# Cross attention with one ring of four PSUM banks, a later output projection and two value projections moved into the batch

## Chip, cores and metric

One core of a Trainium2 chip runs the whole program. The metric is the device time of one execution in microseconds, taken as the median of several runs. Engines by name: TensorE (PE, weight loads PEld), VectorE (DVE), ScalarE (ACT), GpSimd (POOL), SyncE (SP, here the queue of transfers).

## The reference, cut to what matters

A decoder layer over x of 16 batches of 256 tokens, 512 wide, in fp32: a self attention, a cross attention and a layer of eight experts of which each batch uses two, each added to its input and normalised. The change concerns the cross attention:

```python
q = (query @ Wq).reshape(Bq, Sq, 16, 64).transpose(0, 2, 1, 3)   # k, v from the context alike
scores = jnp.einsum('bhqd,bhkd->bhqk', q, k) / jnp.sqrt(jnp.float32(64))
scores = jnp.where(jnp.abs(idx[:, None] - idx[None, :]) > 128, -jnp.inf, scores)
out = jnp.einsum('bhqk,bhkd->bhqd', jax.nn.softmax(scores, axis=-1), v)
x = _layernorm(x + out.transpose(0, 2, 1, 3).reshape(Bq, Sq, 1024) @ Wo)
```

## The kernel before

Three stages run one behind the other: self attention, cross attention (names with c_), experts. To keep fp32 exactness with fp32r matmuls each operand is split: a high part, which ScalarE copies out of PSUM, and a low part, which VectorE makes by subtracting the high part from the same bank. A product is then three matmuls (`product3`, lines 48 to 50).

The cross attention takes the 16 batches one after the other, and each batch in eight pairs of heads. Its steps, written as (kind, number) in orders by hand, one order for each engine, are:

- S m: the scores of pair m on TensorE into two banks of their own; VectorE takes the maxima, ScalarE the exponentials with their sums, and GpSimd normalises the probabilities, first head j = 0, then j = 1 (`normalise`, lines 958 and 961).
- T m j: four transposes of the probabilities (line 1131), copied by ScalarE (c_pTh) and split by VectorE (c_pTl).
- V m: probabilities times values, eight matmuls (1140, 1141); ScalarE copies the low half (c_low_o), VectorE adds (c_o), ScalarE copies the high part (c_oTh), GpSimd makes the low part (c_oTl, `output_low`). All of that but c_oTl is one step "out" on ScalarE and VectorE.
- y m: the output projection of pair m, six matmuls, summed over the pairs in two banks (c_Y).
- prj m: queries and keys of pair m, 24 matmuls (c_F); nprj 0 is that of the next batch.
- nx 0 to 3: the next batch's input and context, transposed (1167); nv 0 to 3: the next batch's values, twelve matmuls each into c_v; nS 0: the next batch's first scores.
- end: VectorE adds c_Y to acc and takes mean and variance; GpSimd then makes rstd (lines 979, 981); norm: VectorE normalises acc, SyncE stores it as x2; xt 0 and 1: TensorE transposes it, for the experts and the pooled sum (c_pooled); SyncE stores that and loads acc anew.

Every engine works off its order strictly, and waits by semaphores. The eight PSUM banks are S 2, T 2 (shared in turn by T, xt, nx and nv), F 1, O 1 (V) and Y 2. A step that uses a T bank waits until VectorE has released the use two earlier. The order of a batch on TensorE ends with T 7, nprj 0, V 7, nv 0, y 6, nv 1, nv 2, nS 0, y 7, nv 3; the next batch begins with prj 1, xt 0, T 0.

Of the kernel before, what the change touches and what calls it, by code (L numbers as in the profile page):

```python
# [19 lines left out]
P = 128  # L20
# [4 lines left out]
ALU = mybir.AluOpType  # L25
# [679 lines left out]
PE2 += [("nprj", 0), ("V", 7), ("nv", 0), ("y", 6), ("nv", 1), ("nv", 2), ("nS", 0), ("y", 7), ("nv", 3)]  # L705
FIRST_PE2 = [("nx", j) for j in range(4)] + [("nprj", 0), ("nv", 0), ("nv", 1), ("nv", 2), ("nS", 0), ("nv", 3)]
LAST_PE2 = [st for st in PE2 if st[0] not in ("nx", "nprj", "nv", "nS")] + [("lxt", 0), ("lxt", 1)]


def pair_act(m):  # L710

    steps = [("S", m)] if m else []
    steps += [("prj", m + 1)] if m + 1 < PAIRS else []
    steps += [("xt", m)] if m < 2 else []
    steps += [("out", m - 1)] if m else []
    steps += {PAIRS - 2: [("nx", 0)], PAIRS - 1: [("nx", 2), ("nx", 3)]}.get(m, [])
    steps += [("T", m, 0), ("T", m, 1)]
    return steps + ([("nx", 1)] if m == PAIRS - 2 else [])
# [23 lines left out]
LAST_DVE2 = [st for st in DVE2 if st[0] not in ("nx", "nprj", "nv", "nS")] + [("lnorm", 0), ("lxt", 0), ("lxt", 1)]  # L742

RING2 = ("T", "xt", "lxt", "nx", "nv")
FIRST_USES = 8
BODY_USES = 2 * PAIRS + 10


class Turns:
# [3 lines left out]
    def __init__(self, base):  # L753
        self.base, self.n = base, 0

    def next(self, step):

        if step[0] not in RING2:
            return None, None
        self.n += 1  # L760
        return (self.n - 1) % 2, self.base + self.n


def turns_to(order, step):
    return sum(st[0] in RING2 for st in order[:order.index(step) + 1])


def cross_attention(nc, x1, context, weights, x2, x2T, pooled_out, raw, w_in):
# [4 lines left out]
    with ExitStack() as ctx:  # L773
# [6 lines left out]
        def banks(name, n):  # L780
# [135 lines left out]
        def _(sp):  # L916
            sp.sem_inc(s["outT_done"], 16)

            def batch(b, more):
                if more:  # L920
                    if isinstance(b, int) and b == 0:
                        sp.wait_ge(s["t_ready"], turns_to(FIRST_PE2, ("nx", 3)))
                    else:
                        sp.wait_ge(s["t_ready"], FIRST_USES + BODY_USES * (b - 1) + turns_to(PE2, ("nx", 3)))
                    load_inputs(sp, b + 1)
                store(b - 1)
                store_transposed(b, FIRST_USES + BODY_USES * b + turns_to(ACT2, ("xt", 1)))
# [16 lines left out]
            store_transposed(B, FIRST_USES + BODY_USES * (B - 1) + turns_to(LAST_ACT2, ("lxt", 1)))  # L944
            sp.wait_ge(s["t_dve"], 2 + FIRST_USES + BODY_USES * (B - 1) + 2 * PAIRS + 4)
# [6 lines left out]
        def _(pool):  # L952
            pool.sem_inc(s["rstd_ready"], 1)

# [27 lines left out]

        @block.scalar
        def _(act):
            def body(b, order, ring, first):
                for step in order:
                    kind, i = step[:2]
                    bank, use = ring.next(step)
# [8 lines left out]
                    elif kind == "T":  # L997
                        j = step[2]
                        act.wait_ge(s["t_ready"], use)
                        act.activation(pTh[j][:, :, :], T_ps[bank][:, :], ACT.Copy).then_inc(s["t_hi"], 1)  # L1000
                    elif kind in ("prj", "nprj"):
                        act.wait_ge(s["f_ready"], pair_count(b, step))
                        act.activation(qkh[i % 2][:, :, :], F_ps[:, :], ACT.Copy).then_inc(s["f_hi"], 1)
                    elif kind == "out":

                        act.wait_ge(s["pv_done"], PAIRS * b + i + 1)
                        for j in range(2):
                            last = act.activation(low_o[high_rows[j], :], O_ps[high_rows[1 - j], j * L:(j + 1) * L], ACT.Copy)
                        last.then_inc(s["low_ready"], 1)
                        act.wait_ge(s["o_sum"], PAIRS * b + i + 2)  # L1010
                        act.activation(oTh[i % 2][:, :], o[i % 2][:, :], ACT.Copy).then_inc(s["o_hi"], 1)
                    elif kind == "nx":
                        act.wait_ge(s["t_ready"], use)
                        act.activation(inTh[:, i // 2, 2 * (i % 2):2 * (i % 2) + 2, :], T_ps[bank][:, :], ACT.Copy).then_inc(s["t_hi"], 1)
                    elif kind == "nv":
                        act.wait_ge(s["t_ready"], use)
                        act.activation(v[i // 2][:, 4 * (i % 2):4 * (i % 2) + 4, 0:4:3, :], T_ps[bank][:, :]
                                       .rearrange("p (m j d) -> p m j d", j=2, d=D2), ACT.Copy).then_inc(s["t_hi"], 1)
                    elif kind in ("xt", "lxt"):
                        act.wait_ge(s["outT_done"], 16 * (b + (kind == "lxt") + 1))  # L1020
                        act.wait_ge(s["t_ready"], use)
                        act.activation(outT[:, 2 * i:2 * i + 2, :], T_ps[bank][:, :], ACT.Copy).then_inc(s["t_hi"], 1)

            body(-1, FIRST_ACT2, Turns(0), True)
            with act.Fori(0, B - 1) as b:
                body(b, ACT2, turns(b), False)
            body(B - 1, LAST_ACT2, turns(B - 1), False)

        @block.vector
        def _(dve):  # L1030
# [702 lines left out]
```

## Time and profile before

| | us |
|---|---|
| median of three runs (3790.05 to 3799.07) | 3791.0 |
| the profiled execution | 3787.7 |
| its span, first to last instruction | 3785.9 |
| TensorE busy in the span | 3521.3 (93%) |
| VectorE, ScalarE, GpSimd busy | 1793.8, 1573.5, 1242.3 |

Busy times are of one profiled execution. In the views below a line such as L1131 is one of the kernel, an operation is written out<-in, xN counts the instructions merged in one row, and square brackets hold the idle time ahead of it on its engine and what ended that. The clock of TensorE is given as a share of 2.4 GHz.

### The profile page before, as it was taken

To read this page: it belongs to the slowest core of one execution; us is meant where nothing else is said; L and a number is where in the kernel's file an instruction comes from. 1 tells how busy PE (TensorE), PEld (TensorE's weight loads), DVE (VectorE), ACT (ScalarE), POOL (GpSimd) and SP (SyncE) were. 2 spreads that over 40 slices of the span, in tenths; PEclk is the share of its full clock that TensorE was granted. 3 is DMA by queue.
4 is the path that set the end of the run, shared out by engine and by line. 5 is a ranking of instruction groups with operands and counts; after the bars stand their busy time and mean duration, and the time that the engine had idled before them with its cause. 6 is when DMAs were issued, how large, how long until landed. Compare 5 with 4: busy or idle time off the path is not lost. (4 is left out here: it accounts for less than half of the span.)

```text
span 3785.9 us, 70048 instructions
## 1 busy us (share of the span) xinstructions
PE 3521.3 (93%) x24247; PEld 3102.0 (82%) x24247; DVE 1793.8 (47%) x3006; ACT 1573.5 (42%) x3695; POOL 1242.3 (33%) x1751
## 2 busy tenths in 40 slices
PE   7999999996899999899999986999999999999998
PEld 5888888885787788787888775989999888988987
DVE  5566667665455555555555554242223344243241
ACT  2444444344445555555555553242223344243241
POOL 4445545452334444433344330222111111111122
PEclk8899999997999999999999998999999999999999
DMA  2010000003100100010100003131113134133231
GB/s 80 23 33 25 25 33 33 28 22 128 40 28 33 39 28 28 28 39 33 39 28 28 28 17 130 55 138 58 53 53 138 50 140 143 67 121 138 83 111 42
DMA packets 97817, 225.76 MB, mean 60 GB/s; under 512 B 7792, under 2 KB 8048, under 8 KB 97776
## 3 DMA queue, kind: packets, MB, share of 16 engines
q1 hardware_dynamic: 83952, 174.89, 13.2%
q0 software_dynamic: 13824, 50.34, 3.7%
q8 instruction: 24, 0.39, 0.0%
q14 instruction: 17, 0.14, 0.0%
HBM read 165.40 MB, written 59.80 MB: 59 GB/s over the span
## 5 line engine op out<-in xcount | busy, mean ns | idle before, releaser
L48 PE MATMUL e_H<-e_xh,e_w1h 128*128 128x256 f32 x2048 | 582.9, 285 | 25.7 <-DVE e_xl L1604 13.0
L1516 ACT ACTIVATE e_hf<-e_H,e_b1cur 128x256 f32<-128x256 f32 x512 | 214.5, 471 | 905.5 <-PE e_H L50 904.9
L50 PE MATMUL e_H<-e_xh,e_w1l 128*128 128x256 f32 x2048 | 582.5, 284 | 0.0
L49 PE MATMUL e_H<-e_xl,e_w1h 128*128 128x256 f32 x2048 | 582.5, 284 | 0.0
L1579 DVE TENSOR_TENSOR e_hl<-e_hf,e_hh 128x512 fp32r<-128x512 f32 x256 | 165.7, 689 | 836.6 <-ACT e_hh L1522 836.6
L48 PEld LDWEIGHTS e_H<-e_xh,e_w1h 128*128 128x128 f32 x2048 | 395.6, 193 | 33.6 <-issue 15.9
L48 PE MATMUL e_Y<-e_w2h,e_hh 128*128 128x512 f32 x1024 | 400.4, 391 | 3.8 <-DVE e_hl L1579 3.2
L49 PE MATMUL e_Y<-e_w2l,e_hh 128*128 128x512 f32 x1024 | 400.1, 391 | 0.0
L49 PEld LDWEIGHTS e_H<-e_xl,e_w1h 128*128 128x128 f32 x2048 | 395.8, 193 | 4.6
L50 PE MATMUL e_Y<-e_w2h,e_hl 128*128 128x512 f32 x1024 | 398.5, 389 | 0.0
L50 PEld LDWEIGHTS e_H<-e_xh,e_w1l 128*128 128x128 f32 x2048 | 395.5, 193 | 0.0
L958 POOL TENSOR_TENSOR c_rsum<-c_sums,c_minus 128x2 f32<-128x2 f32 x256 | 180.4, 705 | 393.9 <-ACT c_probs L994 393.9
L994 ACT ACTIVATE c_probs<-c_S,c_negmax 128x256 f32<-128x256 f32 x512 | 235.5, 473 | 168.3 <-DVE c_negmax L1043 168.3
L48 PE MATMUL c_F<-c_inTh,c_wh 128*128 128x256 f32 x1024 | 299.3, 292 | 1.4 <-DVE c_inTl L1063 1.4
L50 PE MATMUL c_F<-c_inTh,c_wl 128*128 128x256 f32 x1024 | 290.3, 284 | 0.0
L49 PE MATMUL c_F<-c_inTl,c_wh 128*128 128x256 f32 x1024 | 290.2, 283 | 0.0
L1131 PE MATMUL c_T<-c_ident,c_probs 128*128 128x128 f32 x1024 | 163.2, 284 | 105.5 <-DVE c_inTl L1063 57.4
L961 POOL TENSOR_SCALAR c_probs<-c_probs,c_rsum 128x256 f32<-128x256 f32 x512 | 239.7, 481 | 52.7 <-POOL c_rsum L958 52.7
L1131 PEld LDWEIGHTS c_T<-c_ident,c_probs 128*128 128x128 f32 x1024 | 115.2, 142 | 150.5 <-POOL c_probs L961 87.0
L1477 POOL DMA_DIRECT2D x<-e_acc x32 | 23.7, 740 | 646.0 <-DVE e_mv L1624 646.0
L449 ACT ACTIVATE a_probs<-a_S,a_negmax 128x128 f32<-128x128 f32 (+1 forms) x512 | 166.3, 440 | 165.6 <-DVE a_negmax L527 165.6
L48 PEld LDWEIGHTS e_Y<-e_w2h,e_hh 128*128 128x128 f32 x1024 | 192.8, 188 | 41.0 <-DVE e_hl L1579 3.4
(219 smaller groups left out, 8758.1 us busy)
## 6 DMA issues: line engine op xcount, KB each, us to landing
e_raw<-in_L_ffn_W_dram SPq DMA_DIRECT2D x64, 1024.0 KB, 7.7
e_xraw<-x2T SPq DMA_DIRECT2D x32, 512.0 KB, 3.3
e_acc<-x POOLq DMA_DIRECT2D x32, 512.0 KB, 4.2
x<-e_acc POOLq DMA_DIRECT2D x32, 512.0 KB, 3.1
out_dram<-e_res POOLq DMA_DIRECT2D x32, 512.0 KB, 3.2
a_xs<-in_x_dram SPq DMA_DIRECT2D x17, 512.0 KB, 3.5
x<-c_acc SPq DMA_DIRECT2D x17, 512.0 KB, 2.8
x2T<-c_outT SPq DMA_DIRECT2D x17, 512.0 KB, 2.9
```

The lines of the kernel that those rows point to most:

```text
L48: pe.matmul(out, sh, mh, start=first, stop=False)
L49: pe.matmul(out, sh, ml, start=False, stop=False)
L50: return pe.matmul(out, sl, mh, start=False, stop=last)
L449: last = act.activation(probs[:, j, S_COL[t]], S_ps[:, j, S_COL[t]], ACT.Exp, bias=negmax[:, t, j:j + 1])
L958: pool.tensor_tensor(rsum[:, j, :], sums[:, j, :], minus[:, :], ALU.pow).then_inc(s["own_pool"], 1)
L961: last = pool.tensor_scalar(probs[j][:, t, :], probs[j][:, t, :], rsum[:, j, t:t + 1], 1.0, ALU.mult, ALU.mult)
L994: last = act.activation(probs[j][:, t, :], S_ps[j][:, t * L:(t + 1) * L], ACT.Exp, bias=negmax[:, j, t:t + 1], accum_out=sums[:, j, t:t + 1])
L1131: last = pe.transpose(T_ps[bank][:, a * L + t * P:a * L + (t + 1) * P], probs[j][:, t, a * P:(a + 1) * P], ident[:, :])
L1477: pool.dma_start(x2[b + 1].rearrange("(t p) d -> p t d", p=P), acc[:, :, :]).then_inc(s["acc_done"], 16)
L1516: last = act.activation(hf[j][:, a, :], H_ps[2 * (c % 2) + j][:, a * L:(a + 1) * L], ACT.Gelu, bias=b1cur[:, FT * c + 2 * j + a:FT * c + 2 ...
L1579: dve.tensor_tensor(hl[c % 2][:, 2 * j:2 * j + 2, :], hf[j][:, :, :], fp(hh[c % 2][:, 2 * j:2 * j + 2, :]), ALU.subtract).then_inc(s["h_lo ...
```

## The change

Only the cross attention is edited. The banks T, F and O become one ring of four (c_R), which T, prj, V, nv, nx and xt use in TensorE's order; a use waits until VectorE has released the use four earlier, and xt counts as two uses. VectorE's releases are counted by one semaphore. The steps move: nv 1 and nv 3 become v 1 and v 3 of the batch itself, at pairs 1 and 2; xt goes to pairs 3 and 4; all four nx to pair 7; y m - 2 becomes y m - 3, with two of them in pair 7. On ScalarE the copy of the high part of the output leaves "out" and comes as "outhi" behind T. On GpSimd the rstd of a batch is made behind the first pair's normalisation of the next; VectorE's norm moves to pair 1. There are two c_low_o buffers and three each of c_oTh and c_oTl.

```diff
 def pair_pe(m):
     steps = [("S", m)] if m else []
-    steps += [("prj", m + 1)] if m + 1 < PAIRS else []
-    steps += [("y", m - 3)] if m == PAIRS - 1 else []
+    steps += [("prj", m + 1)] if m + 1 < PAIRS else [("nx", 0), ("nx", 1)]
     steps += [("V", m - 1)] if m else []
-    steps += {0: [("xt", 0)], 1: [("xt", 1)], PAIRS - 2: [("nx", 0)], PAIRS - 1: [("nx", 2)]}.get(m, [])
-    steps += [("y", m - 2)] if 2 <= m and m != PAIRS - 2 else []
-    steps += {PAIRS - 1: [("nx", 3)]}.get(m, [])
-    steps += [("T", m, 0), ("T", m, 1)]
-    return steps + ([("nx", 1)] if m == PAIRS - 2 else [])
+    steps += {1: [("v", 1)], 2: [("v", 3)], 3: [("xt", 0)], 4: [("xt", 1)], PAIRS - 1: [("nx", 2), ("nx", 3)]}.get(m, [])
+    steps += [("y", m - 3)] if m >= 3 else []
+    steps += [("y", m - 2)] if m == PAIRS - 1 else []
+    return steps + [("T", m, 0), ("T", m, 1)]
...
-PE2 += [("nprj", 0), ("V", 7), ("nv", 0), ("y", 6), ("nv", 1), ("nv", 2), ("nS", 0), ("y", 7), ("nv", 3)]
-FIRST_PE2 = [("nx", j) for j in range(4)] + [("nprj", 0), ("nv", 0), ("nv", 1), ("nv", 2), ("nS", 0), ("nv", 3)]
-LAST_PE2 = [st for st in PE2 if st[0] not in ("nx", "nprj", "nv", "nS")] + [("lxt", 0), ("lxt", 1)]
+PE2 += [("nprj", 0), ("V", 7), ("nv", 0), ("y", 6), ("nS", 0), ("nv", 2), ("y", 7)]
+FIRST_PE2 = [("nx", j) for j in range(4)] + [("nprj", 0), ("nv", 0), ("nS", 0), ("nv", 2)]
...
 def pair_act(m):
     steps = [("S", m)] if m else []
-    steps += [("prj", m + 1)] if m + 1 < PAIRS else []
-    steps += [("xt", m)] if m < 2 else []
-    steps += [("out", m - 1)] if m else []
-    steps += {PAIRS - 2: [("nx", 0)], PAIRS - 1: [("nx", 2), ("nx", 3)]}.get(m, [])
-    steps += [("T", m, 0), ("T", m, 1)]
-    return steps + ([("nx", 1)] if m == PAIRS - 2 else [])
+    steps += [("prj", m + 1)] if m + 1 < PAIRS else [("nx", 0), ("nx", 1)]
+    steps += [("V", m - 1)] if m else []
+    steps += {1: [("v", 1)], 2: [("v", 3)], 3: [("xt", 0)], 4: [("xt", 1)], PAIRS - 1: [("nx", 2), ("nx", 3)]}.get(m, [])
+    return steps + [("T", m, 0), ("T", m, 1)] + ([("outhi", m - 1)] if m else [])
...
 def pair_dve(m):
-    steps = [("S", m)] if m else []
-    steps += [("T", m - 1, 1)] if m else []
-    steps += [("nx", 1)] if m == PAIRS - 1 else []
-    steps += [("prj", m + 1)] if m + 1 < PAIRS else []
-    steps += [("xt", m)] if m < 2 else []
-    steps += [("out", m - 1)] if m else []
-    steps += {PAIRS - 2: [("nx", 0)], PAIRS - 1: [("nx", 2), ("nx", 3)]}.get(m, [])
+    steps = [("S", m), ("T", m - 1, 1)] if m else []
+    steps += [("prj", m + 1)] if m + 1 < PAIRS else [("nx", 0), ("nx", 1)]
+    steps += [("V", m - 1)] if m else []
+    steps += {1: [("v", 1), ("norm", 0)], 2: [("v", 3)], 3: [("xt", 0)], 4: [("xt", 1)], PAIRS - 1: [("nx", 2), ("nx", 3)]}.get(m, [])
     return steps + [("T", m, 0)]
-DVE2 = [("norm", 0)] + [st for m in range(PAIRS) for st in pair_dve(m)]
-DVE2 += [("T", 7, 1), ("nprj", 0), ("out", 7), ("nv", 0), ("nv", 1), ("nv", 2), ("nS", 0), ("end", 0), ("nv", 3)]
+DVE2 = [st for m in range(PAIRS) for st in pair_dve(m)]
+DVE2 += [("T", 7, 1), ("nprj", 0), ("V", 7), ("nv", 0), ("nS", 0), ("nv", 2), ("end", 0)]
...
+RBANKS2 = 4
+SLOTS2 = {"T": 1, "prj": 1, "nprj": 1, "V": 1, "v": 1, "nv": 1, "nx": 1, "xt": 2, "lxt": 1}
...
+class Ring2:
+    def __init__(self, b):
...
+        self.place, n = {}, 0
+        for st in order:
+            if st[0] in SLOTS2:
+                self.place[st] = n
+                n += SLOTS2[st[0]]
+    def bank(self, step):
+        return (self.shift + self.place[step]) % RBANKS2
+    def use(self, step):
+        return self.base + self.place[step] + 1
+    def freed(self, step):
+        return self.use(step) + SLOTS2[step[0]] - 1 + RBANKS2
...
+            def deviation(b, own):
+                stand(pool, s["stat"], b + 1, s["stood"])
+                pool.tensor_scalar(ve[:, :], mv[:, :, 1], EPS, None, ALU.add).then_inc(s["own_pool"], 1)
+                pool.wait_ge(s["own_pool"], own.next())
+                pool.tensor_tensor(rstd[:, :], ve[:, :], half[:, :], ALU.pow).then_inc(s["rstd_ready"], 1)
+            def batch(b, own, follows):
                 for m in range(PAIRS):
                     normalise(b, m, 0, own)
                     normalise(b, m, 1, own)
                     if m:
                         output_low(b, m - 1)
+                    elif follows:
+                        deviation(b - 1, own)
                 output_low(b, PAIRS - 1)
-                stand(pool, s["stat"], b + 1, s["stood"])
-                pool.tensor_scalar(ve[:, :], mv[:, :, 1], EPS, None, ALU.add).then_inc(s["own_pool"], 1)
-                pool.wait_ge(s["own_pool"], own.next())
-                pool.tensor_tensor(rstd[:, :], ve[:, :], half[:, :], ALU.pow).then_inc(s["rstd_ready"], 1)
+            batch(0, OwnSteps(), False)
+            with pool.Fori(1, B) as b:
+                batch(b, OwnSteps((2 * PAIRS + 1) * b - 1), True)
+            deviation(B - 1, OwnSteps((2 * PAIRS + 1) * B - 1))
...
-                    elif kind == "out":
-                        act.wait_ge(s["pv_done"], PAIRS * b + i + 1)
+                    elif kind == "V":
+                        act.wait_ge(s["r_dve"], ring.freed(("V", i - 2)) if i > 1 else ring.base + RBANKS2)
                         for j in range(2):
-                            last = act.activation(low_o[high_rows[j], :], O_ps[high_rows[1 - j], j * L:(j + 1) * L], ACT.Copy)
+                            last = act.activation(low_o[i % 2][high_rows[j], :], ps[high_rows[1 - j], j * L:(j + 1) * L], ACT.Copy)
                         last.then_inc(s["low_ready"], 1)
-                        act.wait_ge(s["o_sum"], PAIRS * b + i + 2)
-                        act.activation(oTh[i % 2][:, :], o[i % 2][:, :], ACT.Copy).then_inc(s["o_hi"], 1)
+                    elif kind == "outhi":
+                        act.wait_ge(s["r_dve"], ring.freed(("V", i)))
+                        act.activation(oTh[i % 3][:, :], o[i % 2][:, :], ACT.Copy).then_inc(s["o_hi"], 1)
```

## Rows read from the trace of the kernel before

**Rows 1.** By stretch: length, busy PE, PEld, DVE, ACT, POOL, clock, DMA share, GB/s.
```profile
925.00:2281.00 1356.00, 1208.13 (x8840) 1053.29 (x8840) 712.20 (x1192) 712.34 (x1959) 535.34 (x942) 0.98 0.10 33
...
1468.69:1550.17 81.48, 74.71 (x553) 65.16 (x554) 43.16 (x74) 43.50 (x123) 32.67 (x59) 1.00 0.10 32
```

**Rows 2.** SyncE's queue in time: start us, duration us, instruction.
```profile
1058.64 0.40 SPq L933 DMA_DIRECT2D x<-c_acc  x1
...
1550.17 0.40 SPq L933 DMA_DIRECT2D x<-c_acc  x1
...
1632.97 0.40 SPq L933 DMA_DIRECT2D x<-c_acc  x1
...
2205.79 0.38 SPq L933 DMA_DIRECT2D x<-c_acc  x1
```

**Rows 3.** TensorE in time, one of the long batches.
```profile
1354.38 1.11 PE L1131 MATMUL c_T<-c_ident,c_probs 128*128 128x128 f32 x4 [2.61 <-DVE c_inTl L1063]
```

**Rows 4.** A plain batch in time, TensorE and one row of ScalarE.
```profile
1471.18 0.66 PE L1131 MATMUL c_T<-c_ident,c_probs 128*128 128x128 f32 x4 [1.15 <-POOL c_probs L961]
...
1478.95 0.65 PE L1131 MATMUL c_T<-c_ident,c_probs 128*128 128x128 f32 x4 [1.17 <-DVE c_pooled L1073]
...
1486.84 0.66 PE L1131 MATMUL c_T<-c_ident,c_probs 128*128 128x128 f32 x4 [0.36 <-POOL c_probs L961]
...
1517.23 0.58 ACT L1014 ACTIVATE c_inTh<-c_T 128x512 fp32r<-128x512 f32 x1
...
1518.66 0.65 PE L1131 MATMUL c_T<-c_ident,c_probs 128*128 128x128 f32 x4 [2.61 <-DVE c_inTl L1063]
...
1527.28 1.25 PE L1131 MATMUL c_T<-c_ident,c_probs 128*128 128x128 f32 x8 [1.22 <-DVE c_inTl L1063]
```

**Rows 5.** Who TensorE waited for, 925 to 2281: us, times, longest.
```profile
PE c_T L1131 <- DVE c_inTl L1063: 57.4, 30, 2.6
...
PE c_T L1131 <- POOL c_probs L961: 25.8, 34, 1.2
...
PE c_T L1131 <- DVE c_pooled L1073: 19.9, 17, 1.2
```

**Rows 6.** A middle pair in time, all engines.
```profile
1494.98 0.38 PE L1122 MATMUL c_S<-c_qkh 64*128 64x256 f32 x2
...
1497.52 0.68 DVE L1048 TENSOR_TENSOR c_pTl<-c_T,c_pTh 128x512 fp32r<-128x512 f32 x1
...
1498.75 0.21 ACT L994 ACTIVATION_READ_ACCUMULATOR c_probs<-c_S,c_negmax 128x1 f32 x1
...
1498.97 0.28 PE L1140 MATMUL c_O<-c_pTh,c_v 128*128 128x256 f32 x1
...
1499.09 0.28 PE L1141 MATMUL c_O<-c_pTl,c_v 128*128 128x256 f32 x1
...
1499.81 0.69 DVE L1052 TENSOR_TENSOR c_qkl<-c_F,c_qkh 128x512 fp32r<-128x512 f32 x1 [1.61 <-ACT c_qkh L1003]
...
1500.93 0.86 DVE L1058 TENSOR_TENSOR c_o<-c_O,c_low_o 64x256 f32<-64x256 f32 x2 [0.44 <-ACT c_low_o L1008]
...
1500.94 0.93 POOL L961 TENSOR_SCALAR c_probs<-c_probs,c_rsum 128x256 f32<-128x256 f32 x2 [0.21 <-POOL c_rsum L958]
...
1501.33 1.25 PE L1131 MATMUL c_T<-c_ident,c_probs 128*128 128x128 f32 x8
...
1502.51 0.39 PE L1122 MATMUL c_S<-c_qkh 64*128 64x256 f32 x2
```

**Rows 7.** VectorE and GpSimd at the seam of two batches.
```profile
1544.63 1.29 DVE L1085 TENSOR_TENSOR c_acc<-c_Y,c_acc 128x512 f32<-128x512 f32 x2 [0.17 <-PE c_Y L50]
...
1547.84 0.23 POOL L979 TENSOR_SCALAR c_ve<-c_mv 128x2 f32<-128x2 f32 x1 [12.52 <-DVE c_mv L1093]
...
1549.00 1.00 DVE L1079 TENSOR_SCALAR c_acc<-c_acc,c_mv,c_rstd 128x512 f32<-128x512 f32 x2 [0.39 <-POOL c_rstd L981]
```

**Rows 8.** DMA issues: count, KB each, median us from issue to landing.
```profile
c_acc<-x SPq DMA_DIRECT2D x16, 512.0 KB, 4.0
```

More of the change, by code:

```diff
@@ L744, with last_of @@
[L744 to L765, printed above, removed]
+def last_of(order, *more):
+    return [st for st in order if st[0] not in ("nx", "nprj", "nv", "nS")] + list(more)
@@ new lines, with slots @@
+LAST_PE2 = last_of(PE2, ("lxt", 0), ("lxt", 1))
+LAST_ACT2 = last_of(ACT2, ("lxt", 0), ("lxt", 1))
+LAST_DVE2 = last_of(DVE2, ("lnorm", 0), ("lxt", 0), ("lxt", 1))
+RBANKS2 = 4
+SLOTS2 = {"T": 1, "prj": 1, "nprj": 1, "V": 1, "v": 1, "nv": 1, "nx": 1, "xt": 2, "lxt": 1}
+def slots(order):
+    return sum(SLOTS2.get(st[0], 0) for st in order)
+USES_FIRST2, USES_BODY2 = slots(FIRST_PE2), slots(PE2)
+assert USES_BODY2 % RBANKS2 == 0
+class Ring2:
+    def __init__(self, b):
+        order = PE2
+        if isinstance(b, int):
+            order = {-1: FIRST_PE2, B - 1: LAST_PE2}.get(b, PE2)
+        self.base = 0 if isinstance(b, int) and b < 0 else USES_FIRST2 + USES_BODY2 * b
+        self.shift = 0 if isinstance(b, int) and b < 0 else USES_FIRST2
+        self.place, n = {}, 0
[9 more added lines that the diff above has]
+        return self.use(step) + SLOTS2[step[0]] - 1 + RBANKS2
@@ L894, in cross_attention @@
         pTl = [sb(f"c_pTl{j}", [P, T, L], F32R) for j in range(2)]
-        low_o = sb("c_low_o", [P, L])
+        low_o = [sb(f"c_low_o{i}", [P, L]) for i in range(2)]
         o = [sb(f"c_o{i}", [P, L]) for i in range(2)]
-        oTh = [sb(f"c_oTh{i}", [P, L], F32R) for i in range(2)]
-        oTl = [sb(f"c_oTl{i}", [P, L], F32R) for i in range(2)]
+        oTh = [sb(f"c_oTh{i}", [P, L], F32R) for i in range(3)]
+        oTl = [sb(f"c_oTl{i}", [P, L], F32R) for i in range(3)]
         bn = sb("c_bn", [P, T, 6])
@@ L975, in _, with body @@
                         output_low(b, m - 1)
+                    elif follows:
+                        deviation(b - 1, own)
                 output_low(b, PAIRS - 1)
-                stand(pool, s["stat"], b + 1, s["stood"])
-                pool.tensor_scalar(ve[:, :], mv[:, :, 1], EPS, None, ALU.add).then_inc(s["own_pool"], 1)
-                pool.wait_ge(s["own_pool"], own.next())
-                pool.tensor_tensor(rstd[:, :], ve[:, :], half[:, :], ALU.pow).then_inc(s["rstd_ready"], 1)
+            batch(0, OwnSteps(), False)
+            with pool.Fori(1, B) as b:
+                batch(b, OwnSteps((2 * PAIRS + 1) * b - 1), True)
+            deviation(B - 1, OwnSteps((2 * PAIRS + 1) * B - 1))
         @block.scalar
         def _(act):
-            def body(b, order, ring, first):
+            def body(b, order):
+                ring = Ring2(b)
                 for step in order:
                     kind, i = step[:2]
-                    bank, use = ring.next(step)
+                    if kind in SLOTS2:
+                        ps = R_ps[ring.bank(step)]
+                        act.wait_ge(s["r_ready"], ring.use(step))
                     if kind in ("S", "nS"):
@@ L1012, in body @@
                     elif kind == "nx":
[L1013 to L1018, printed above, removed]
+                        act.activation(inTh[:, i // 2, 2 * (i % 2):2 * (i % 2) + 2, :], ps[:, :], ACT.Copy).then_inc(s["x_hi"], 1)
+                    elif kind in ("v", "nv"):
+                        act.activation(v[i // 2][:, 4 * (i % 2):4 * (i % 2) + 4, 0:4:3, :], ps[:, :]
+                                       .rearrange("p (m j d) -> p m j d", j=2, d=D2), ACT.Copy).then_inc(s["v_hi"], 1)
@@ L1019, in body @@
                     elif kind in ("xt", "lxt"):
                         act.wait_ge(s["outT_done"], 16 * (b + (kind == "lxt") + 1))
-                        act.wait_ge(s["t_ready"], use)
-                        act.activation(outT[:, 2 * i:2 * i + 2, :], T_ps[bank][:, :], ACT.Copy).then_inc(s["t_hi"], 1)
-            body(-1, FIRST_ACT2, Turns(0), True)
+                        act.activation(outT[:, 2 * i:2 * i + 2, :], ps[:, :], ACT.Copy).then_inc(s["xt_hi"], 1)
+            body(-1, FIRST_ACT2)
@@ L1025, in _, with body @@
             with act.Fori(0, B - 1) as b:
-                body(b, ACT2, turns(b), False)
-            body(B - 1, LAST_ACT2, turns(B - 1), False)
+                body(b, ACT2)
+            body(B - 1, LAST_ACT2)
         @block.vector
         def _(dve):
-            dve.sem_inc(s["t_dve"], 2)
-            dve.sem_inc(s["f_dve"], 1)
-            dve.sem_inc(s["o_sum"], 1)
+            dve.sem_inc(s["r_dve"], RBANKS2)
             dve.sem_inc(s["y_dve"], 1)
-            def body(b, order, ring, own):
+            def body(b, order, own):
+                ring = Ring2(b)
@@ L1037, in body @@
                 for step in order:
                     kind, i = step[:2]
-                    bank, use = ring.next(step)
+                    ps = R_ps[ring.bank(step)] if kind in SLOTS2 else None
                     if kind in ("S", "nS"):
@@ L1060, in body @@
+                        last.then_inc(s["r_dve"], 1)
                     elif kind == "nx":
                         half_of = (slice(None), i // 2, slice(2 * (i % 2), 2 * (i % 2) + 2))
-                        dve.wait_ge(s["t_hi"], use)
-                        dve.tensor_tensor(inTl[half_of], T_ps[bank][:, :].rearrange("p (a q) -> p a q", a=2), fp(inTh[half_of]),
-                                          ALU.subtract).then_inc(s["t_dve"], 1)
-                    elif kind == "nv":
-                        dve.wait_ge(s["t_hi"], use)
+                        dve.wait_ge(s["x_hi"], 4 * (b + 1) + i + 1)
@@ L1094, in body @@
                         last.then_inc(s["stat"], 1)
-            body(-1, FIRST_DVE2, Turns(0), OwnSteps())
+            body(-1, FIRST_DVE2, OwnSteps())
             with dve.Fori(0, B - 1) as b:
-                body(b, DVE2, turns(b), OwnSteps(b))
-            body(B - 1, LAST_DVE2, turns(B - 1), OwnSteps(B - 1))
+                body(b, DVE2, OwnSteps(b))
+            body(B - 1, LAST_DVE2, OwnSteps(B - 1))
         @block.tensor
         def _(pe):
-            def body(b, order, ring, first):
-                turned = {}
+            def body(b, order, first):
+                ring = Ring2(b)
                 for step in order:
                     kind, i = step[:2]
-                    bank, use = ring.next(step)
-                    if use is not None:
-                        turned[step] = use + 2
-                        pe.wait_ge(s["t_dve"], use)
+                    if kind in SLOTS2:
+                        ps = R_ps[ring.bank(step)]
+                        pe.wait_ge(s["r_dve"], ring.use(step))
                     if kind in ("S", "nS"):
@@ L1114, in body @@
                             pe.wait_ge(s["exp_done"], 2 * n)
-                        pe.wait_ge(s["f_dve"], n + 2)
+                        pe.wait_ge(s["r_dve"], ring.freed(made_by(step)) if made_by(step) in ring.place else ring.base + RBANKS2)
                         qh, ql = qkh[i % 2], qkl[i % 2]
@@ L1141, in body @@
                                 last = pe.matmul(to, pair, pTl[j][:, a, :], start=False, stop=a == 1)
-                        last.then_inc(s["pv_done"], 1)
+                        last.then_inc(s["r_ready"], 1)
                     elif kind in ("prj", "nprj"):
                         if kind == "nprj":
-                            pe.wait_ge(s["t_dve"], turned["nx", 3])
-                        pe.wait_ge(s["f_dve"], pair_count(b, step))
+                            pe.wait_ge(s["r_dve"], ring.freed(("nx", 3)))
@@ L1179, in body, with made_by @@
                                 k = 2 * i + a
-                                last = pe.transpose(T_ps[bank][:, a * L + t * P:a * L + (t + 1) * P], acc[:, t, k * P:(k + 1) * P], ident[:, :])
-                        last.then_inc(s["t_ready"], 1)
-            body(-1, FIRST_PE2, Turns(0), True)
+                                last = pe.transpose(ps[:, a * L + t * P:a * L + (t + 1) * P], acc[:, t, k * P:(k + 1) * P], ident[:, :])
+                        last.then_inc(s["r_ready"], SLOTS2[kind])
+            def made_by(step):
+                return ("nprj", 0) if step[0] == "nS" else ("prj", step[1])
+            body(-1, FIRST_PE2, True)
             with pe.Fori(0, B - 1) as b:
-                body(b, PE2, turns(b), False)
-            body(B - 1, LAST_PE2, turns(B - 1), False)
+                body(b, PE2, False)
+            body(B - 1, LAST_PE2, False)
 FC = 4
```

96 lines of the change are left out of this document (46 added, 50 removed).

## The prediction

> **What bounds the kernel now.** I read busy times and granted clock by stretch first, then the stores of the stage on SyncE's queue, then who waited for whom on TensorE, then the instructions in order of time through one batch.
>
> The stretches [rows 1] give the cross attention 1356 us of the span. In one plain batch, 1468.69 to 1550.17, TensorE is busy 74.71 of 81.48 us at a granted clock of 1.00, VectorE and ScalarE 43 each, GpSimd 33. TensorE is the bound. Since the diff takes no matmul away, what can be won is its idle time, 6.8 us a batch. The other two stages are not touched.
>
> The stores of normalised x2 [rows 2] give the period: fourteen distances between 1058.64 and 2205.79, nine of about 81.5 us (such as the one ahead of 1550.17, which is the batch of rows 1) and five of 82.80 (such as 1550.17 to 1632.97). The 1.32 us more of the five is the clock: in such a batch the four transposes behind the longest wait take 1.11 us [rows 3], in a plain one 0.65 [rows 4]. That is the lower level, 1.2 GHz, and ahead of it TensorE had done only transposes and waiting since its last V matmul.
>
> The waits [rows 5] name one instruction, the transposes of the probabilities ("T"): 57.4 us for c_inTl, 25.8 for GpSimd's probabilities, 19.9 for c_pooled, together 103.1. One batch shows where [rows 4]: 1.15 us at pair 0, 1.17 at pair 1, 0.36 at pair 2, 2.61 at pair 6, 1.22 at pair 7: 6.51.
>
> They have different causes. At pair 6, nx 0 stands ahead of T in TensorE's order and takes one of the two T banks; its copy on ScalarE stands behind pair 5's output, which waits for VectorE. At pair 7 three nx pass through the same two banks. At pair 1 xt holds the bank (c_pooled). But that pair is also short: GpSimd's second head is normalised 6.9 us after the start of S (1500.94 + 0.93 - 1494.98 [rows 6]). S of pair 1 starts 0.59 after 1471.18, at 1471.77, so T could not have run before 1478.67; it ran at 1478.95. A bank alone would win 0.3 there; only work put ahead of T wins the rest. Pair 2's 0.36 is the same shortage. At pair 0 GpSimd was late: it had stood 12.52 us for the variance [rows 7], and the new batch's probabilities came behind it.
>
> **A pair as the unit.** In a middle pair TensorE goes without a gap [rows 6]: S starts at 1494.98, V at 1498.97, T at 1501.33, the next S at 1502.51. S with prj is 3.99 us, V with y 2.36, a T 0.59. Matmuls of 256 columns start 0.12 us apart there, so V's eight take 0.96 and prj's 24 take 2.9, which leaves 1.1 for S and 1.40 for y. A v step has twelve matmuls of y's size for y's six: 2.8 us, an estimate. nx and xt, four transposes, take 0.5. Counted from the start of S: the low half of the second T of the pair before is done at 3.22 (1497.52 + 0.68), the exponentials at 3.98, the second head's normalisation at 6.9. Counted from the start of V: prj's low half is done at 1.53, the sum of V at 2.82.
>
> **The change, part by part.** The instructions stay: 8 S, 8 prj, 16 T, 8 V, 8 y, 4 v, 4 nx, 2 xt a batch. Dense TensorE time is unchanged, 74.7 us.
>
> *One ring of four banks.* A use waits for the release of the use four earlier; I walked the order of a whole batch. In pairs 5 and 6 that is the same step one pair ago, free for over 3 us. In pairs 3 and 4, where xt counts double, the second T waits for V of its own pair: released 2.82 us after V starts, wanted at 0.96 + 0.5 + 1.40 + 0.59 = 3.45: slack 0.5, no wait. In pairs 1 and 2 the uses are older still. Pair 6's 2.61, pair 7's 1.22 and the bank's part at pair 1 go.
>
> *v 1 and v 3 into pairs 1 and 2.* The second T there comes 1.1 + 2.9 + 0.96 + 2.8 + 0.6 = 8.4 us after S, past the 6.9 that GpSimd needs. The rest of pair 1's 1.17 and pair 2's 0.36 go. At the seam nothing waits for the two steps that left.
>
> *The variance behind pair 0 on GpSimd.* The second T of pair 0 comes 1.1 + 2.8 + 1.4 + 2.9 + 0.6 = 8.8 us after nS (v 2, y 7, prj 1 and the first T lie between), 6.9 are needed, and GpSimd now takes the probabilities first: the 1.15 goes. Behind the moved wait on GpSimd stands pair 1's normalisation, due over 3 us later. VectorE's norm moves with it to pair 1, behind v 1, where the rstd is some 9 us old. It takes 1.00 us [rows 7] ahead of S 2's maximum and delays that by 0.65; pair 2's cover of 1.5 us (8.4 less 6.9) hides it. Without that cover it would cost 0.65 a batch.
>
> *Later output projection, outhi behind T on ScalarE.* y (m - 3) needs an output made most of a pair earlier. ScalarE's T copies and outhi end some 1.2 us into the next pair, ahead of its exponentials at about 2. Nothing.
>
> Three waits are added that the trace of before does not have.
>
> (a) Pair 7, V 6 needs the low half of pair 6's second T, which VectorE makes behind S 7's maximum: 3.28 us after S with 0.06 to release. With nx 0 and nx 1 in y 4's place V's first head ends at 1.1 + 1.0 + 0.5 = 2.6: 0.7 us idle, where y 4, 0.4 longer than two nx, leaves 0.3 now. Net 0.4; bounds 0 (the engines run ahead) and 0.8.
>
> (b) nx 3 needs the bank of nx 0, whose copy on ScalarE stands behind S 7's exponentials: 3.98, then a copy of 0.58 [rows 4], a subtraction of 0.69 [rows 6], 0.2 for hand-overs: 5.45. nx 2 ends at 3.28 + 0.55 + 0.5 = 4.3: 1.15 us idle. Bounds 0 and 1.9 (one more copy with its hand-over, 0.7, going first). The copies queued behind nx 0, of nx 1 and V 6, hold nothing: T wants their banks from 8.7 on.
>
> (c) Pair 0 has lost its xt, and S 1 follows prj 1 by two T only: 1.18 us against 1.53 + 0.1 for the low half: 0.45 us. VectorE's end step, at most 3.2 us from 1544.63 until GpSimd takes the variance [rows 7], ends some 0.4 before prj 1's subtraction, which comes 2.9 + 0.84 behind y 7. Bounds 0 and 0.9, where end is late.
>
> **The sum.** A batch: 6.51 - 0.4 - 1.15 - 0.45 = 4.5 us. Fifteen batches with a successor: 67.7. The last has no nx: 1.15 + 1.17 + 0.36 - 0.45, less 0.3 for a later V 6: 1.9. Ahead of the first batch four nx no longer share two banks: 0.8 (one subtraction with its hand-over). Together 70.4 us. The five long batches lose 5 x 1.32 = 6.6 more if the clock holds: the stretch at pair 6 with nothing but transposes and waiting is gone, and the one that takes its place, S 7's end to y 4, has V's eight matmuls in it. I take 77.
>
> The profiled execution took 3787.7 us (span 3785.9), 3.3 below the median of 3791.0. 3787.7 - 77 = 3710.7; against the median, 3714.
>
> **Rivals.**
>
> 1. *The clock falls at pair 7 of every batch.* 15 x 1.32 in place of five: 70.4 - 13.2 = 57 won, 3734. For it: transposes and waiting fill most of that stretch, and the clock fell in five batches behind such work. Against it: V's matmuls stand in its middle. The Trainium skill, "TensorE: Matmul & The Clock Gate", Part 4, says that transposes don't count as busy for the clock. Rows 3 agree; by that rule this rival's time would come out.
>
> 2. *Waits grow, as every bank is now released in VectorE's one order.* The thinnest slacks are 0.5 us (pairs 3 and 4) and 0.4 (VectorE at the seam). With (a) to (c) at their upper bounds, 1.6 us more, and 1 us of a wait that I did not see, 77 shrinks by 39: 3753.
>
> 3. *None of the added waits shows,* since the engines run ahead of what I took from a middle pair: 103 + 0.8 + 6.6 won, 3681. Against it: in-order queues, from which (b) follows.
>
> 4. *Slower: the reload of acc.* xt moves from pairs 0 and 1 to pairs 3 and 4, and behind it on SyncE's queue the store of x2T and the reload of acc. From xt 1's copy to the end step remain three pairs and the seam, about 39 us. The transfer lands in 4.0 [rows 8]. If it took 39, VectorE would stand in end and S 1 would be late one for one; from 39 + 77 / 15 = 44 us on it decides, and at 45 the time is 3804. Nothing in the stretch speaks for it: the DMA engines are busy 0.10 of the time [rows 1].
>
> 5. *No change:* idle time only moves, as would the same transfer at 44.
>
> **How the numbers follow.** The forecast's case has 0.55 (its own range 3700 to 3726), rival 1 0.2, rival 2 0.09, rival 3 0.05, rival 4 0.06 as slower for any such reason, rival 5 0.05. About 0.3% (11 us) is what a measurement of this kernel can tell from no change. Faster 0.89, same 0.05, slower 0.06. The range 3690 to 3755 leaves out rivals 3 to 5 and the edge of rival 2, under 0.2.
>
> **What would show it.** Right: T gone from the list of waits with c_inTl and c_pooled; nx waiting for c_inTl about 1.15 us in fifteen batches, V for c_pTl about 0.7, S for c_qkl about 0.45; stores of x2 77.0 us apart, TensorE busy over 96% of a batch. Wrong: half-speed matmuls behind pair 7's nx, T waiting for c_o, VectorE's end step waiting for a transfer, or stores still 80 us apart.

## The result and the profile after

The changed kernel takes 3683.78 us (median of four runs, 3676.1 to 3684.09) beside 3790.53 (3787.89 to 3799.07) for the kernel before: ratio 0.971, interval 0.969 to 0.973, 106.75 us won. Forecast was faster, 3714 with a range down to 3690: the sign is right, the size is not, and the time lies under the range.

Page of the profile after, busy time by engine:

```profile
span 3682.2 us, 70591 instructions
PE 3493.3 (95%) x24247; PEld 3096.1 (84%) x24247; DVE 1791.9 (49%) x3006; ACT 1563.5 (42%) x3695; POOL 1246.8 (34%) x1751
```

Stretches of the kernel after: ahead of the cross attention, the cross attention (from the load of its first weights to the first load of the next stage), behind it, and one batch; columns as in [rows 1].

```profile
0.00:930.79 930.79, 869.34 (x6168) 727.86 (x6168) 591.96 (x1180) 362.99 (x870) 433.45 (x513) 0.90 0.11 40
930.79:2180.32 1249.53, 1176.89 (x8840) 1048.34 (x8840) 709.83 (x1192) 702.04 (x1959) 539.02 (x942) 0.98 0.10 36
2180.32:3682.20 1501.88, 1447.11 (x9239) 1319.90 (x9239) 490.15 (x634) 498.45 (x866) 274.36 (x297) 0.98 0.27 95
...
1364.27:1439.42 75.15, 73.15 (x555) 65.22 (x554) 43.00 (x75) 42.88 (x122) 32.92 (x59) 1.00 0.10 35
```

The same cuts before gave 925.46, 1355.89 and 1504.55: 106.4 us left the cross attention, and the other two, whose code is the same, moved by +5.3 and -2.7. In one batch [rows 1] TensorE's idle time went from 6.77 to 2.00 us. That is 4.8, and the batch is 6.3 shorter: the other 1.56 came out of TensorE's *busy* time, with the same matmuls (the count differs by two at the cuts). The weight loads (PEld) were busy 65.16 us before and 65.22 after. A column of busy time that shrinks by itself while the one beside it stands still is what has to be explained.

The stores of normalised x2 after, answering [rows 2]:

```profile
1063.60 0.40 SPq L948 DMA_DIRECT2D x<-c_acc  x1
...
1364.27 0.40 SPq L948 DMA_DIRECT2D x<-c_acc  x1
1439.42 0.40 SPq L948 DMA_DIRECT2D x<-c_acc  x1
...
2115.88 0.38 SPq L948 DMA_DIRECT2D x<-c_acc  x1
```

All fourteen distances are 75.1 to 75.2 (1052.28 in all, against 1147.15), none longer: the five of 82.80 have no successor. So 14 x 6.31 + 5 x 1.32 = 94.9 of the 106.4 are in these; 11.5 lie ahead of the first mark and behind the last, which also stands a pair later in its batch now.

TensorE's waits after, 925 to 2181, as in [rows 5], and the three of one batch in time:

```profile
PE c_R L1188 <- DVE c_inTl L1086: 12.1, 15, 0.8
PE c_R L1162 <- DVE c_pTl L1070: 11.9, 17, 1.5
PE c_S L1145 <- DVE c_qkl L1074: 8.7, 16, 0.6
```

```profile
1480.41 0.39 PE L1162 MATMUL c_R<-c_pTh,c_v 128*128 128x256 f32 x1 [0.63 <-DVE c_pTl L1070]
1482.39 0.66 PE L1188 MATMUL c_R<-c_ident,c_xs 128*128 128x128 f32 x4 [0.81 <-DVE c_inTl L1086]
...
1504.27 0.39 PE L1145 MATMUL c_S<-c_qkh 64*128 64x256 f32 x2 [0.54 <-DVE c_qkl L1074]
```

T is gone from the list. What stands are the three waits forecast as (a), (b), (c): 0.63, 0.81, 0.54.

**The weight loads.** Waits on the weight-load row (PEld) of the kernel before, 930 to 2281, and three rows of its plain batch in time (pair 0; pairs 3 and 4, middle pairs):

```profile
PEld c_T L1131 <- POOL c_probs L961: 87.0, 118, 1.5
```

```profile
1471.18 0.42 PEld L1131 LDWEIGHTS c_T<-c_ident,c_probs 128*128 128x128 f32 x4 [1.39 <-POOL c_probs L961]
...
1494.39 0.42 PEld L1131 LDWEIGHTS c_T<-c_ident,c_probs 128*128 128x128 f32 x4 [0.23 <-POOL c_probs L961]
...
1501.92 0.42 PEld L1131 LDWEIGHTS c_T<-c_ident,c_probs 128*128 128x128 f32 x4 [0.24 <-POOL c_probs L961]
```

The same of the kernel after, 935 to 2181, and one batch's pairs 5 and 7:

```profile
PEld c_R L1154 <- POOL c_probs L977: 7.4, 30, 0.3
```

```profile
1393.83 0.42 PEld L1154 LDWEIGHTS c_R<-c_ident,c_probs 128*128 128x128 f32 x4 [0.24 <-POOL c_probs L977]
...
1407.24 0.42 PEld L1188 LDWEIGHTS c_R<-c_ident,c_xs 128*128 128x128 f32 x4 [1.04 <-DVE c_inTl L1086]
```

The wait that the matmul row puts at 1.15 [rows 4] is 1.39 here, and in middle pairs, where the matmul row has no wait at all, the load of the second T stood 0.23 or 0.24 for GpSimd. On the matmul row GpSimd's probabilities held T 34 times for 25.8 us [rows 5]; on this row 118 times for 87.0 (some of it, as at pair 7, where the bank came last).

In a plain batch before, the load of T waited 0.38, 1.39 (pair 0), 1.41, 0.59, 0.23, 0.24, 0.23 (pairs 1 to 5), 2.84 (6), 1.45 and 0.18 (7): 8.94 us, where the matmul row shows 6.51. After, 0.24 and 0.26 remain in pairs 5 and 6. The added waits are on this row 0.83 - 0.32 (V 6 stood that long before), 1.04, and 0.78 - 0.17 (the 0.17 stands at every other S): 2.16. So 8.94 - 0.50 - 2.16 = 6.28, against 6.31 measured.

How long two T take with and without such a stop, in the kernel after (TensorE, pair 3, where xt stands ahead, and pair 5):

```profile
1376.29 0.60 PE L1201 MATMUL c_R<-c_ident,c_acc 128*128 128x128 f32 x4
1376.64 0.48 PE L48 MATMUL c_Y<-c_wh,c_oTh 128*128 128x512 f32 x1
...
1378.12 1.04 PE L1154 MATMUL c_R<-c_ident,c_probs 128*128 128x128 f32 x8
1379.08 0.39 PE L1145 MATMUL c_S<-c_qkh 64*128 64x256 f32 x2
...
1393.22 1.26 PE L1154 MATMUL c_R<-c_ident,c_probs 128*128 128x128 f32 x8
1394.42 0.38 PE L1145 MATMUL c_S<-c_qkh 64*128 64x256 f32 x2
```

From the first T to the next S are 0.96 us in pair 3 and 1.20 in pair 5, although none of these rows shows idle time. In pairs 3 and 4 the weight-load row has no stop any more: the moved xt, 0.35 us each, delays the second T there.

### The profile page after: what moved, and what is told of

Its sections match the earlier page's. It is cut to its first block and busy times, and to the rows that moved or that the text cites. A ratio compares the mean times of both kernels' runs of the same rounds, so it can differ in the third digit from the quotient of the medians.

```text
span 3682.2 us, 70591 instructions
## 1 busy us (share of the span) xinstructions
PE 3493.3 (95%) x24247; PEld 3096.1 (84%) x24247; DVE 1791.9 (49%) x3006; ACT 1563.5 (42%) x3695; POOL 1246.8 (34%) x1751
## 5 line engine op out<-in xcount | busy, mean ns | idle before, releaser
L48 PE MATMUL c_R<-c_inTh,c_wh 128*128 128x256 f32 x1024 | 299.1, 292 | 1.5 <-DVE c_inTl L1086 1.5
L50 PE MATMUL c_R<-c_inTh,c_wl 128*128 128x256 f32 x1024 | 290.5, 284 | 0.0
L49 PE MATMUL c_R<-c_inTl,c_wh 128*128 128x256 f32 x1024 | 290.3, 283 | 0.0
L50 PEld LDWEIGHTS e_Y<-e_w2h,e_hl 128*128 128x128 f32 x1024 | 193.0, 188 | 41.3
L49 PEld LDWEIGHTS e_Y<-e_w2l,e_hh 128*128 128x128 f32 x1024 | 193.5, 189 | 35.2
```

The costliest lines, as they stand in the source:

```text
L48: pe.matmul(out, sh, mh, start=first, stop=False)
L49: pe.matmul(out, sh, ml, start=False, stop=False)
L50: return pe.matmul(out, sl, mh, start=False, stop=last)
```

## The experiments

Each was run beside the kernel before; ratios are against that. "Batch" is the distance of two stores of x2; 75.17 in the kernel after.

**e1, e2: GpSimd's share of a T.** The kernel before and the kernel after, each with the second head's second half left unnormalised:

```diff
-                for t in range(T):
+                for t in range(T - j):
```

> The kernel before, with the second half of the second head of each pair left unnormalised on GpSimd (one of four multiplications of about 0.47 us a pair left out, so its output is not the reference's). Theory H, that GpSimd's second head holds the second T even in middle pairs that show no gap on TensorE: pair 2 goes from 7.89 to 7.33 us, pairs 3, 4 and 5 from 7.54 to 7.32, pair 0 loses 0.47 of its wait; a plain batch 81.48 to 79.8 us, the kernel some 27 us shorter, about 3763. Rival D, that two T cost TensorE 1.18 us by themselves: only the waits that show go, 0.36 at pair 2 and 0.47 at pair 0; a plain batch 80.65, 13 us shorter, about 3777.

3776.65 us, ratio 0.9957 (0.9939 to 0.9975); plain batch 80.05. TensorE in time, the starts of S in the middle pairs:

```profile
1485.35 0.39 PE L1122 MATMUL c_S<-c_qkh 64*128 64x256 f32 x2
...
1492.68 0.39 PE L1122 MATMUL c_S<-c_qkh 64*128 64x256 f32 x2
...
1500.02 0.38 PE L1122 MATMUL c_S<-c_qkh 64*128 64x256 f32 x2
...
1507.33 0.39 PE L1122 MATMUL c_S<-c_qkh 64*128 64x256 f32 x2
```

A middle pair is 7.33 us in place of 7.53 to 7.55, pair 2 7.45 (it was 7.90), pair 1 unchanged (c_pooled holds it, 1.18). Pair 0 won 0.35 and not 0.47, as c_pooled holds it too now (0.80 in place of 1.15). Middle pairs had a wait in them. The total came near the rival's number for another reason: in the profiled execution the clock fell in twelve batches, not five, and took back 1.1 to 1.4 us in each. The pairs decide, not the total.

> The changed kernel with the same multiplication left out. Theory H: pairs 5 and 6, where two T still take 1.20 us, go from 7.55 to 7.33 us, all other pairs stay; the batch 75.17 to 74.7, the kernel 7 us shorter, about 3677. Rival D: the batch stays at 75.17, since no wait for GpSimd shows on TensorE.

3670.96, 0.9678 (0.9658 to 0.9698); batch 74.70. The distance S 5 to S 6 went from 7.56 to 7.33 and S 6 to S 7 from 7.55 to 7.32, although the matmul row of the kernel after shows no wait there. Those are the 0.24 and 0.26 of the weight loads.

**e3: v 1 and v 3 back at the seam,** all else as after.

```diff
-    steps += {1: [("v", 1)], 2: [("v", 3)], 3: [("xt", 0)], 4: [("xt", 1)], PAIRS - 1: [("nx", 2), ("nx", 3)]}.get(m, [])
+    steps += {3: [("xt", 0)], 4: [("xt", 1)], PAIRS - 1: [("nx", 2), ("nx", 3)]}.get(m, [])
-PE2 += [("nprj", 0), ("V", 7), ("nv", 0), ("y", 6), ("nS", 0), ("nv", 2), ("y", 7)]
+PE2 += [("nprj", 0), ("V", 7), ("nv", 0), ("y", 6), ("nv", 1), ("nv", 2), ("nS", 0), ("y", 7), ("nv", 3)]
```

> The changed kernel with v 1 and v 3 put back as nv 1 and nv 3 at the seam; ring, GpSimd's order and all else as changed. Theory C, that work ahead of T and not a bank is what pairs 1 and 2 needed: both pairs fall from 8.69 to only 7.4 us as the second T waits for GpSimd until 6.9 after S; of the 5.5 us moved 2.6 come off, a batch 78.1 us, the kernel some 44 us longer, about 3727. Rival, that the four banks alone took these waits away: the batch stays near 75.2 and the time near 3684.

3731.4, 0.9834 (0.9815 to 0.9854); batch 78.41. TensorE's waits:

```profile
PE c_R L1154 <- POOL c_probs L977: 37.5, 34, 1.2
```

Pairs 1 and 2 stand 1.15 and 1.16 for GpSimd again, with four banks in place. Of the 6.31 us the two moved steps are worth 3.2.

**e4: the variance back ahead of pair 0 on GpSimd,** all else as after.

```diff
-                    elif follows:
-                        deviation(b - 1, own)
                 output_low(b, PAIRS - 1)
+                deviation(b, own)
```

> The changed kernel with GpSimd's rstd back at the end of its batch, ahead of the next batch's first probabilities. Theory: the wait at pair 0 comes back larger than it was, because v 2, not nv 3, is what now stands at the seam and S 1 follows T: the variance is there 3.2 us behind y 7, rstd 1.0 later, two normalised heads 1.9 and 3.8 later, S 1 about 4.2 us later than now; a batch 79.4, the kernel 65 us longer, about 3749. Rival, that this edit is worth what the wait showed before, 1.15 us a batch: 76.3 a batch, 18 us longer, about 3702.

3779.92, 0.9961 (0.9947 to 0.9974); batch 81.9, 2.5 over the forecast. TensorE in time, pair 0 and what follows:

```profile
1549.12 0.66 PE L1151 MATMUL c_R<-c_ident,c_probs 128*128 128x128 f32 x4 [3.31 <-POOL c_probs L977]
1550.93 1.12 PE L1151 MATMUL c_R<-c_ident,c_probs 128*128 128x128 f32 x4 [1.15 <-POOL c_probs L977]
...
1554.39 0.41 PE L50 MATMUL c_R<-c_inTh,c_wl 128*128 128x256 f32 x1
1554.60 0.41 PE L48 MATMUL c_R<-c_inTh,c_wh 128*128 128x256 f32 x1
...
1556.79 0.28 PE L50 MATMUL c_R<-c_inTh,c_wl 128*128 128x256 f32 x1
1556.90 0.28 PE L48 MATMUL c_R<-c_inTh,c_wh 128*128 128x256 f32 x1
```

The two waits are the forecast ones. What was not forecast: behind them prj's matmuls start 0.21 us apart until about 1556.5, then 0.12, so TensorE runs at 1.2 GHz for some 5.6 us, in every batch. At 0.21 in place of 0.12 that loses 2.4 us, the excess over the forecast. The profiled execution took 3789.6, the longest of the six and 9.7 above their median, so in the others the falls may have cost less.

**e5, e6: three and two banks** in the new order, xt one use each.

```diff
-RBANKS2 = 4
+RBANKS2 = 3
```

> The changed kernel with a ring of three banks (a use waits for the use three earlier, xt counts once); orders unchanged, one PSUM bank unused. Theory B, that a bank more or less matters only in pair 7: V 6 waits whole for T's low half, nx 2 for nx 0; +0.7 us in pair 7, none elsewhere; a batch 75.9, some 11 us longer than the changed kernel, about 3695. Rival, that four banks are what removed the waits of 2.61, 1.22 and 1.17 us: these come back, 5 us a batch, about 3760.

3693.21, 0.9719 (0.970 to 0.9738); batch 75.76, and four of the fourteen 77.2, where the clock falls (in the profiled execution, 3700.25, the longest of the four). V 6 waits 1.10 in place of 0.63. Without the falls the fourth bank is worth 0.6 us a batch here. Pair 7 of one of the four, TensorE:

```profile
1332.69 0.39 PE L1162 MATMUL c_R<-c_pTh,c_v 128*128 128x256 f32 x1 [1.10 <-DVE c_pTl L1070]
...
1334.68 1.71 PE L1188 MATMUL c_R<-c_ident,c_xs 128*128 128x128 f32 x8 [0.77 <-DVE c_inTl L1086]
...
1337.04 0.63 PE L50 MATMUL c_Y<-c_wh,c_oTl 128*128 128x512 f32 x1
1337.47 0.63 PE L48 MATMUL c_Y<-c_wh,c_oTh 128*128 128x512 f32 x1
...
1338.62 0.40 PE L48 MATMUL c_Y<-c_wh,c_oTh 128*128 128x512 f32 x1
1338.86 0.40 PE L49 MATMUL c_Y<-c_wl,c_oTh 128*128 128x512 f32 x1
```

The matmuls of y start 0.43 us apart and then 0.24 to 0.23: the clock was at 1.2 GHz here, although V's eight matmuls stand between the two waits. In the batches of 75.76 the same two waits are as long, and it did not fall.

> The changed kernel with a ring of two banks. Theory B: middle pairs still lose nothing (T's bank is prj's of the same pair, released 5.6 us after S, and T comes after 6.3), but pair 7 loses 4.4 us, the seam 1.2, pairs 1 and 2 some 1.8 and 2.2, pairs 3 and 4 0.6 each; a batch some 86 us, longer than the kernel before, about 3850 before any fall of the clock. Rival, that orders alone carry the gain: a batch near 76, about 3700.

3875.04, 1.020 (1.0182 to 1.0218): slower than before. Batches of 86.2, and ten of the fourteen of about 88.4 with a fall of the clock, which the forecast left out. TensorE's waits for the two banks are spread over V, T, prj and nx:

```profile
PE c_R L1154 <- DVE c_v L1092: 29.4, 28, 1.1
PE c_R L1188 <- DVE c_pTl L1070: 21.6, 14, 1.5
PE c_R L48 <- DVE c_qkl L1074: 19.2, 42, 0.5
```

**e7, e8, e9: the remaining waits.** e7 lays y 4 behind nx 1 and y 5 between nx 2 and nx 3, ahead of V 6's and nx 3's waits:

```diff
-    steps += [("prj", m + 1)] if m + 1 < PAIRS else [("nx", 0), ("nx", 1)]
+    steps += [("prj", m + 1)] if m + 1 < PAIRS else [("nx", 0), ("nx", 1), ("y", m - 3)]
...
-    steps += [("y", m - 3)] if m >= 3 else []
-    steps += [("y", m - 2)] if m == PAIRS - 1 else []
+    steps += [("y", m - 3)] if 3 <= m < PAIRS - 1 else []
```

> The changed kernel with only TensorE's order of pair 7 edited: y 4 ahead of V 6 and y 5 ahead of nx 3. Theory: the waits for T's low half (0.63) and for nx 0 (0.81) go, as projection work covers them; the next step, nprj, then waits for nx 3's split at 8.1 us after S 7 where it now starts at 9.3: a batch 74.0 us, 18 us shorter than the changed kernel, about 3666. Rival, that VectorE and ScalarE set the end of pair 7 as now: nprj stays at 9.3, no change.

3669.49, 0.9662 (0.9637 to 0.9687); batch 74.07. Both waits go; 0.54 for c_inTl comes at the next projection, now close behind nx 3.

e8 makes nv 2 into v 2 of pair 0, between prj 1 and T:

```diff
-PE2 += [("nprj", 0), ("V", 7), ("nv", 0), ("y", 6), ("nS", 0), ("nv", 2), ("y", 7)]
+PE2 += [("nprj", 0), ("V", 7), ("nv", 0), ("y", 6), ("nS", 0), ("y", 7)]
```

> The changed kernel with nv 2 of the seam made v 2 of the batch itself, between prj 1 and the first T of pair 0. Theory: S 1 no longer waits for prj 1's low half (2.8 us of work now lie between), from prj 1's end to S 1 without v 2 it takes 0.96 us and not 1.58: a batch 74.55, 10 us shorter than the changed kernel, about 3674. Rival, that VectorE's end step is then in the way and S 1 waits as long: no change.

3667.31, 0.9656 (0.964 to 0.9673); batch 74.53. S 1's wait is gone. e9 has both edits:

> The changed kernel with both edits of order, y 4 and y 5 between the nx of pair 7 and v 2 in pair 0. They lie in different parts of the batch, so their gains should add: 1.1 + 0.63 us a batch, 73.44; 27 us shorter than the changed kernel, some 3657 beside a kernel before of 3790. Rival, that one of them hands its gain to the other's wait: 74.0 to 74.5 a batch.

3652.82, 0.9634 (0.9612 to 0.9656); batch 73.44, the two gains added.

**e10: e9 with the reciprocals of the sums on VectorE,** 16 fewer small steps a batch on GpSimd.

```diff
-                pool.tensor_tensor(rsum[:, j, :], sums[:, j, :], minus[:, :], ALU.pow)
+                stand(pool, s["inv_ready"], 2 * PAIRS * b + 2 * m + j + 1, s["stood"])
...
+                            dve.reciprocal(rsum[:, j, :], sums[:, j, :]).then_inc(s["inv_ready"], 1)
```

> The same with the reciprocals of the sums made by VectorE instead of GpSimd (the power of minus one, 0.70 us a head, leaves GpSimd's chain). Theory H: pairs 5 and 6 no longer wait for the second head, 0.22 us each; a batch 73.0, 7 us less than both orders alone, some 3650. Rival, that VectorE, which now waits for the exponentials ahead of its end step, brings a new wait at pair 0: no gain or a loss.

3642.35, 0.9609 (0.959 to 0.9627); the fastest of all. One batch, columns as above:

```profile
1345.12:1418.15 73.03, 72.49 (x555) 65.22 (x554) 44.99 (x91) 42.61 (x122) 21.68 (x43) 1.00 0.10 36
```

GpSimd's load falls from 32.9 to 21.7 us and the last two hidden waits go: 0.41 us a batch, of which TensorE's row has 0.40 as *busy* time less (72.89 to 72.49) and none as idle time. The 0.54 ahead of the next projection is the one wait left.

**e11: ScalarE's outhi directly behind V's copy,** ahead of T.

```diff
-    return steps + [("T", m, 0), ("T", m, 1)] + ([("outhi", m - 1)] if m else [])
+    steps += [("V", m - 1), ("outhi", m - 1)] if m else []
```

> The changed kernel with ScalarE's outhi put back directly behind its copy for V, where it waits for VectorE's sum. Theory: that ScalarE frees T sooner is worth nothing, as forecast; nx 3's split ends 8.9 us after S 7, ahead of nprj at 9.3; the batch stays at 75.17, no change. Rival, that the later high part carried some of the gain the forecast missed: 0.5 us or more a batch, 3692 or above.

3680.12, 0.9704 (0.9683 to 0.9725), beside 0.971 (0.969 to 0.973) after; batch 75.32. The total is the same within noise, as costed. The batch is 0.15 us longer: the stop at pair 5 on the weight-load row goes from 0.24 to 0.38.

## Why the prediction was right in direction and short in size

*T's waits for banks go: right.* No T waits for c_inTl or c_pooled. e5 shows that it takes no fourth bank in this order (75.76 with three, 0.6 more), e6 that two don't do. What the ring wins by itself is not shown: nx 0 left pair 6 and xt left pair 1 in the same change, and no run keeps the separate banks with the new order.

*v 1 and v 3 as cover, the variance behind pair 0: right,* and e3 and e4 undo them one by one. They are not terms of one sum: undone alone they cost 3.2 and 6.7 us a batch, together more than the 6.3 that the whole change won. The prediction gave the variance 1.15; in the new order, with less work at the seam, leaving it would have cost 4.2 in waits and 2.5 in clock.

*The three added waits: right.* Forecast 0.4 net, 1.15 and 0.45; measured 0.51, 1.04 and 0.61 on the weight-load row, 2.16 against 2.0 together.

*The clock: right in outcome, its reason not.* No half-speed row in the batches after; 6.6 us came back, and rival 1 did not occur. But V's matmuls in the middle of pair 7, the argument against rival 1, are no safeguard: in e5 they stand there too, V 6 waits 0.47 us longer, and the clock fell at pair 7 in four of fourteen batches. So the kernel after was nearer to rival 1 than the prediction thought, and what kept the clock up in it is not shown. The rule cited with rival 1 (the Trainium skill, "TensorE: Matmul & The Clock Gate", Part 4, transposes don't count as busy the same way) is in keeping with e4, whose falls follow two stands with only transposes between.

*Outhi, the reload of acc: right.* e11 for the first, to 0.15 us a batch; the end step and S 1 wait for no transfer, so rival 4 did not occur.

*"In a middle pair TensorE goes without a gap", "a T 0.59", "Dense TensorE time is unchanged, 74.7 us": wrong.* This is the step that failed. Two T take 0.96 us, and 1.18 to 1.20 where GpSimd holds the second. The matmul row closed the gap because the ends it shows are modelled: the row of eight T reads 1.25 us as if dense. So the removed waits, 6.51 in the sum, were 8.94, of which 0.50 stayed: 8.94 - 0.50 - 2.16 = 6.28 a batch and not 4.5. Fifteen times the 1.8 (fourteen of them measured) is 27 us of the 30 missed. The other 3.3 is what the prediction added from the profiled execution to the median; after, the two are equal. An xt too, taken as 0.5, is 0.35. Nor was the 6.8 us of idle time all that could be won in a batch: e10 won 8.45 (81.48 to 73.03) with the same matmuls.

The Trainium skill, "Perfetto Trace Analysis", section "Tensor Engine Instruction (MATMUL, LD_WEIGHTS)", says that the profiler estimates a matmul's end. Its section "Identifying the Most-Contended Engine" says that busy matmul time is a poor measure of how near the engine is to its limit, and names the weight loads' busy share as one of two better ones. The trace agrees: a batch before and one after, with the same matmuls, read 74.71 and 73.15 busy on the one row, 65.16 and 65.22 on the other. By that column TensorE was 80% busy before, not 92%.

Rival 3 gave nearly the measured time, 3681, by a mechanism that did not occur: it let the added waits vanish, and they are there. Not settled is how the 11.5 us outside the fourteen distances divide (the forecast had 7.4 there), since the other stages, with unchanged code, move by as much.

## What to carry to other kernels

Price a wait ahead of a matmul on the weight-load row, not on the matmul row: here the latter was 0.20 to 0.24 us short at the stops that both show, and showed no wait at all for stops of up to 0.38. That a stretch is dense is shown by starts spaced like those of an undisturbed copy, not by a busy column without gaps. And when banks seem to be what a step waits for, try the order too: two independent steps ahead of the one that waits were worth 3.2 us a batch here, the fourth bank 0.6 and the falls of the clock that came with three.

## What the runs showed of the hardware

A short fall of the clock had a price in each batch: in e4 4.5 us of waiting with transposes between was followed by 5.6 us at 1.2 GHz, 2.4 us lost; in the kernel before, e1 and e5 a fall cost 1.1 to 1.5 (1.32 behind the 2.61 of [rows 3]), in e6 2.3. Equal waits did not always bring one: in the kernel before, the 2.61 brought it in five of the fourteen distances, in e5 1.10 and 0.77 in four. Taking work off GpSimd in e1 shortened the batch and came with more falls, twelve in place of five, so a gain upstream can be paid back in part by the clock. In the kernel after and in e7 to e10 the fourteen distances of each agree within 0.3 us, with no fall in them.
